# GpSimd takes a share of the spread copies in front of the depthwise convolutions

### Which function is being tuned?

```python
# focal block: three levels, kernels 3x3, 5x5, 7x7, each level feeds the next
for l, kw in enumerate((dw0_w, dw1_w, dw2_w)):
    ctx = gelu(dwconv(ctx, kw))
    ctx_all = ctx_all + ctx * gates[..., l:l + 1]
ctx_global = gelu(ctx.mean((1, 2), keepdims=True))
ctx_all = ctx_all + ctx_global * gates[..., FOCAL_LEVEL:FOCAL_LEVEL + 1]
...
# gated block: a fixed 3x3 filter, normalised over the image, gates the input of a 7x7 depthwise convolution
lt = _dwconv(c, kc, pad=1) + 0.5
m = jnp.mean(lt, axis=(2, 3), keepdims=True)
v = jnp.mean((lt - m) ** 2, axis=(2, 3), keepdims=True)
lt = (lt - m) * jax.lax.rsqrt(v + IN_EPS)
c = _dwconv(c * lt, conv_w, pad=KS // 2) + conv_b[None, :, None, None]
```

### What does the change do?

`shares` splits a bank's copies three ways. In front of the second focal level ScalarE, GpSimd and VectorE now take 4, 2 and 6 of the 12 (before: 5, 0, 7), in front of the third 5, 3 and 8 of the 16 (before: 6, 0, 10), in the gated stage 6, 3 and 7 of the 16 (before: 8, 0, 8). GpSimd waits on a semaphore after each copy, and does a bank's copies ahead of its product. TensorE waits for GpSimd's share as well.

```diff
-def shares(shifts, by_act):
+def shares(shifts, by_act, by_pool):
 
     every = [(c, s) for s in range(shifts) for c in range(CG)]
-    return {"act": every[:by_act], "dve": every[by_act:]}
+    return {"act": every[:by_act], "pool": every[by_act:by_act + by_pool], "dve": every[by_act + by_pool:]}
...
-        share = {1: shares(3, 5), 2: shares(4, 6)}
+        alone = ph.sem("alone")
+        share = {1: shares(3, 4, 2), 2: shares(4, 5, 3)}
...
+        def spread_alone(pool, level, bank):
+
+            pool.wait_ge(gelu_done, BANKS * level + bank + 1)
+            done = sum(BANKS * len(share[n + 1]["pool"]) for n in range(level)) + bank * len(share[level + 1]["pool"])
+            for n, (c, s) in enumerate(share[level + 1]["pool"]):
+                nc.gpsimd.tensor_copy(*spread_copy(lev[level + 1], gel[level], bank, c, s, FOCAL[level + 1][0] // 2)).then_inc(alone, 1)
+                pool.wait_ge(alone, done + n + 1)
...
+                            pe.wait_ge(alone, sum(BANKS * len(share[n]["pool"]) for n in range(1, level)) + (bank + 1) * len(share[level]["pool"]))
...
+                pool.wait_ge(cleared, 4)
                 pool.wait_ge(consts_in, 16 * 5)
                 for bank in range(BANKS):
-                    pool.wait_ge(gelu_done, bank + 1)
+                    wait_earlier(pool, gated, bank)
+                    spread_alone(pool, 0, bank)
                     nc.gpsimd.tensor_tensor(groups(acc, bank), groups(gel[0], bank), over_groups(0), ALU.mult).then_inc(gated, 1)
                 for bank in range(BANKS):
-                    pool.wait_ge(gelu_done, BANKS + bank + 1)
+                    if bank == 0:
+                        pool.wait_ge(gated, BANKS)
+                    wait_earlier(pool, early, bank)
+                    spread_alone(pool, 1, bank)
...
-        share = shares(4, 8)
+        alone = ph.sem("alone")
+        share = shares(4, 6, 3)
...
+        def spread_alone(pool, bank):
+
+            pool.wait_ge(gated, bank + 1)
+            for n, (c, s) in enumerate(share["pool"]):
+                nc.gpsimd.tensor_copy(*spread_copy(lev, cm, bank, c, s, PAD)).then_inc(alone, 1)
+                pool.wait_ge(alone, bank * len(share["pool"]) + n + 1)
...
                 pool.wait_ge(cleared, 2)
+                for bank in range(BANKS):
+                    spread_alone(pool, bank)
...
+                    pe.wait_ge(alone, (bank + 1) * len(share["pool"]))
```

### Where does the old version spend its time?

One profiled execution on the slowest core, in us unless ns is written; L12 is line 12 of the kernel. 1 busy time (PEld: TensorE's weight loads), 2 busy tenths in 40 slices (PEclk: granted clock), 3 DMA queues, 4 the chain that ended last, 5 costly groups with the idle time before them and its releaser, 6 DMA issues.

```text
span 733.8 us, 10361 instructions; the slowest of 8 cores (720.8 to 733.8 us)
## 1 busy us (share of the span) xinstructions
PE 574.7 (78%) x4052; PEld 308.4 (42%) x4052; DVE 524.2 (71%) x765; ACT 322.1 (44%) x427; POOL 359.4 (49%) x193
## 2 busy tenths in 40 slices
PE   0866638999873687898988978698985988898795
PEld 0555525665553652232332322233341334566564
DVE  3439923632149515999999999999999998776512
ACT  0329301332138136535773853663942834444331
POOL 4015122321000005699999999699997953221001
PEclk9985557998595869999999999899996899979969
DMA  7920071000010304982232985001020100000000
GB/s 152 238 60 6 16 201 31 1 1 0 24 33 2 88 0 141 234 205 55 86 93 68 220 195 148 29 29 59 29 58 29 26 0 2 1 2 12 13 1 21
DMA packets 28561, 47.88 MB, mean 65 GB/s; under 512 B 18185, under 2 KB 19330, under 8 KB 27586
## 3 DMA queue, kind: packets, MB, share of 16 engines
q1 hardware_dynamic: 28514, 47.23, 25.2%
HBM read 42.20 MB, written 5.01 MB: 64 GB/s over the span
## 4 chain that ended last, share of the span: by engine, by line
DVE 29%; issue 19%; PE 11%; ACT 4%; POOL 0%; DVEq 0%; ACTq 0%
DVE s_banks L1463 12%; DVE s_state L1474 10%; PE s_banks L1825 2%; PE s_banks L1242 1%; PE s_banks L1819 1%; PE s_banks L1280 1%; DVE w_bias L1631 1%; DVE w_peak L1969 1%; DVE s_c_rep L1965 1%; PE s_banks L1753 1%; DVE s_c_rep L1971 1%; ACT s_c_rep L1926 1%; PE s_banks L1733 1%; DVE w_w_n_part L133 1%; ACT s_decay L1362 1%
## 5 line engine op out<-in xcount | busy, mean ns | idle before, releaser
L1548 POOL TENSOR_TENSOR s_state<-s_state,s_c_rep 128x1024 f32<-128x1024 f32 x95 | 222.3, 2365 | 32.8 <-DVE s_state L1474 32.7
L1280 PE MATMUL s_banks<-s_state,ident 128*128 128x512 f32 x384 | 191.2, 630 | 0.9 <-POOL s_state L1548 0.9
L1474 DVE TENSOR_TENSOR_SCAN s_state<-s_decay,s_banks 128x1024 f32<-128x1024 f32 x75 | 171.5, 2287 | 2.8 <-ACT s_decay L1362 0.3
L1280 PEld LDWEIGHTS s_banks<-s_state,ident 128*128 128x128 f32 x384 | 74.7, 200 | 106.0 <-issue 81.6
L1362 ACT ACTIVATE s_decay<-s_dt,s_a_neg 128x1024 f32<-128x1024 f32 x75 | 85.3, 1143 | 41.1 <-DVE s_state L1474 40.7
L1463 DVE TENSOR_TENSOR s_banks<-s_dx,s_banks 128x1024 f32<-128x1024 f32 x75 | 90.7, 1209 | 6.9 <-PE s_banks L1231 5.0
L1237 PE MATMUL s_banks<-s_rows,s_sel 96*128 96x512 bf16 x138 | 44.4, 405 | 41.8 <-DVE s_state L1474 41.8
L1362 ACT ACTIVATE s_banks<-s_dt,s_a_neg 128x1024 f32<-128x1024 f32 x21 | 23.5, 1119 | 86.0 <-DVE s_state L1474 86.0
L1237 PEld LDWEIGHTS s_banks<-s_rows,s_sel 96*128 96x128 bf16 x138 | 11.7, 101 | 94.7 <-DVE s_state L1474 71.2
L1536 POOL TENSOR_TENSOR s_b_rep<-s_dx,s_b_rep 128x1024 f32<-128x1024 f32 x21 | 49.6, 2362 | 0.0
L1474 DVE TENSOR_TENSOR_SCAN s_state<-s_banks,s_b_rep 128x1024 f32<-128x1024 f32 x21 | 47.6, 2266 | 0.0
(11 more groups left out here) (229 smaller groups left out, 952.7 us busy)
## 6 DMA issues: line engine op xcount, KB each, us to landing
s_c_rep<-scratch_rows SPq DMA_DIRECT2D x120, 128.0 KB, 4.7
s_b_rep<-scratch_rows SPq DMA_DIRECT2D x84, 128.0 KB, 2.7
tw_chunk<-in_tw SPq DMA_DIRECT2D x5, 1152.0 KB, 19.6
tw_chunk<-in_tw SPq DMA_DIRECT2D x2, 1536.0 KB, 27.5
scratch_parts<-s_part SPq DMA_DIRECT2D x2, 768.0 KB, 4.0
scratch_rows<-s_rest SPq DMA_DIRECT2D x2, 512.0 KB, 3.1
x<-in_x SPq DMA_DIRECT2D x2, 384.0 KB, 4.3
scratch_mix<-b_acc SPq DMA_DIRECT2D x3, 256.0 KB, 2.7
```

Source lines behind the costliest of these rows:

```text
L1280: last = nc.tensor.matmul(ysum[:, half(h)], k.ident[:, :], state[:, t % RING, half(h)], start=(n == 0), stop=(n == NS - 1))
L1474: nc.vector.tensor_tensor_scan(state[:, t % RING, :], factor, term, 0.0, ALU.mult, ALU.add).then_inc(scanned, 1)
L1548: nc.gpsimd.tensor_tensor(state[:, t % RING, :], state[:, t % RING, :], c_rep[:, n, :], ALU.mult).then_inc(weighted, 1)
```

### How fast was the old version?

| | before |
|---|---|
| median of 3 runs (lowest to highest) | 749.11 us (731.82 to 749.15) |
| profiled execution: its own time | 735.9 us |
| profiled execution: span of the slowest core | 733.8 us |
| spans of the 8 cores | 720.8 to 733.8 us |
| busy: PE (TensorE) | 574.7 us, 78% |
| busy: DVE (VectorE) | 524.2 us, 71% |
| busy: ACT (ScalarE) | 322.1 us, 44% |
| busy: POOL (GpSimd) | 359.4 us, 49% |

### What was expected?

Copying engines were taken to bound both stretches: VectorE the first, ScalarE then VectorE the gated stage. About 3 us plus 1 to 2 us gave about +4 us, set down as 752 us against 749.11, range 733 to 758 us.

### Did it help?

Change in run time: +0.87%.

The changed kernel took 742.38 us (median of 18 runs, 738.30 to 756.95), the kernel before 735.84 us over 18 runs. Two of the three runs shown ahead of the prediction lie 13 us above that median, so 735.84 us is the figure to compare with. The ratio is 1.0087, with a 95% interval of 1.0061 to 1.0114: about 6.4 us slower (4.5 to 8.4). Executions fall into a fast and a slow state, and ratios here compare fast ones only, so that they need not equal the ratio of the two medians. The profiled execution took 738.78 us, with a span of 736.7 us; the mean span of its eight cores rose from 728.1 to 733.3 us.

A forecast was written before the change was run, and what follows sets the result against it.

The forecast's parts named there:

- GpSimd holds VectorE up: Spread copies: VectorE's copies stand still for about 0.77 of GpSimd's working time; a GpSimd copy estimated at 0.6 us.
- The focal stretch: First stretch of spread copies: VectorE saves 3.8 us, loses 6.9 us to 15 GpSimd copies; ends about 3 us later.
- The gated stage: Gated stage: ScalarE's copies (15.31 us) set the end; VectorE becomes the limit, 1 to 2 us later.
- The fetch in the store: First store of the gated stage: the prediction names no instruction fetch and gives it no time.
- The way to the other side: GpSimd's copies don't hold VectorE up: first stretch wins 3.8 us, gated stage about 3.5 us, time 742 us.
- The sum: Whole kernel: both stretches' delays pass through the barriers, about +4 us; predicted 752 us against 749.11 us before.

### Why the direction held and the sum did not

The main cause: GpSimd's copies hold VectorE's copies up, and in the gated stage VectorE's last copy releases the first output, on which a chain of stores and loads hangs. With only the gated stage changed the kernel took 743.32 us, 1.0113 times the kernel before (1.0038 to 1.0189; the lower two of its four executions lie some 3 us above it); with only the focal stretch changed 735.35 us, a ratio of 1.0001. With GpSimd's 9 gated copies left out, the first output came 13.53 us after the start of the gating instead of 16.43. (The start of the gating is the product of VectorE that normalises bank 0, the first output is bank 0's result after its convolution, and the last gate product below is the first one that uses the third bank's load.)

- **GpSimd holds VectorE up: right, its size too large.** The prediction let VectorE lose 0.77 of a GpSimd copy estimated at 0.6 us, 0.46 us for each. Measured: 0.31 us each in the focal stretch and 0.32 in the gated stage, of a GpSimd copy of 0.70 us. A fixed share of GpSimd's time does not fit both kinds of its work: a product or sum cost VectorE 1.01 of its 1.39 us in the kernel before (9.1 of 12.5 us for nine), a copy 0.32 of 0.70. Per instruction both cost VectorE 0.38 us less than their recorded time; that is read from two kinds only, and no run varied it. The Trainium skill's page "SBUF — State Buffer", section "Who interferes with whom", says that VectorE copies can contend with GpSimd for a shared pair of ports, whoever issues first keeping it for the whole instruction, and that ScalarE waits for nobody. The trace agrees on the taking of turns (a VectorE copy took up to 752 ns in the gated stage, 425 at most with GpSimd silent) and on ScalarE (630 ns a copy, 628 before). That only 0.32 of 0.70 us was lost is what was measured, and decides; how much of the 0.70 us is GpSimd's own waiting no run shows.
- **The focal stretch, forecast about 3 us later: 0.7 us.** Taking 9 copies off VectorE gave 3.9 us (forecast 3.8), and 15 GpSimd copies took 4.6 (forecast 6.9). The term was mis-sized by the price above.
- **The gated stage, forecast 1 to 2 us: this step failed.** It took ScalarE's last copy for the end of the stage and counted VectorE's new end from there. (Its own figures, some 18 us against 15.31, give 2.7 us and not 1 to 2.) By that count the change would have gained: VectorE's last copy now ends 14.96 us after its first starts, and ScalarE's 24 copies had taken 15.31. What sets the end is VectorE's last copy, before the change too: bank 0's output is next in VectorE's order, and three stores and loads follow it one by one. ScalarE's end had 3.0 us to spare. With one copy a bank moved from VectorE to ScalarE, ScalarE ended 1.9 us later and the last gate product started at 28.91 us instead of 29.07. Measured from VectorE's own old end, the change costs 3 x (0.97 - 0.43) = 1.6 us: 0.97 us lost to three GpSimd copies in a bank, 0.43 saved by one copy fewer. That is 16.43 instead of 14.83 us to the first output.
- **The fetch in the store: put at nothing.** TensorE's last convolution used to wait for ScalarE, 2.03 us after the first output starts; it now starts with that output, as both wait for VectorE. The 16 KB of instructions fetched about 1.8 us into the convolution then fall into the first store, and one of 16 DMA engines delivers its share late: the load behind the store is issued 4.64 us after the first output, 3.32 before. With VectorE made as late by copies of its own, but the convolution 0.92 us behind the output, the load came at 3.33 us and the last gate product 1.4 us later than before instead of 2.7 to 2.9. That kernel's ratio, 1.0027 (0.9996 to 1.0059), is too wide to split the time in the same way.
- **The way to the other side** (GpSimd's copies hold nobody up) did not come: without GpSimd's gated copies that stage ended 4.1 us earlier than with them (27.61 against 31.74 us to the last gate product).
- **The sum, forecast about +4 and set down as 752 against 749.11 us, or +2.9: measured +6.4 (4.5 to 8.4).** The direction held on the first step, that GpSimd's copies cost VectorE more than they save. The traces place 0.7 us in the focal stretch and 2.7 in the gated stage, 3.4 us in all. That this lies near the forecast +4 is luck: one part was too large by 2.3 us, the other too small and counted from the wrong engine. The other 3.0 us of the 6.4 are not settled. As means of the eight cores of the two profiled executions, the end of the gated stage took 9.40 us instead of 8.86 and the scan, from its first to its last scan instruction, 328.2 instead of 327.5, with nothing changed in either. The first goes with TensorE's granted clock there (0.50 on all eight cores after the change, higher on two of them before); no run isolated either. The absolute 752 us stood on the three runs seen then, of median 749.11 us.

### What carries over to other kernels?

Before you say which engine ends a stage, look for the transfer that the next step waits for, and follow it back to the instruction that released it and to what stands ahead of that instruction in its own engine's order. An engine with a later last instruction may have time to spare (here 3.0 us). Price help from GpSimd by what the helped engine gains per item, against what each item's GpSimd time takes from it: here 0.43 us saved per copy that VectorE gives up, 0.32 us lost per copy that GpSimd takes, and GpSimd took three for each that VectorE gave up in the gated stage.

### What did the runs show of the hardware that was not expected?

Blocks of 16 KB of instructions arrive while the kernel runs (32 packets on the profile's instruction queue, 33 once 160 TensorE instructions were added). They are carried by the DMA engines that carry the kernel's data: after the change, 64 of the first store's 1024 packets, one engine's share, start only after such a fetch has ended, on seven of the eight cores. One block holds up a store of 256 KB by 1.4 us when it falls inside: 4.69 us against 3.33 us to the load behind the store, at the same first output (16.43 and 16.45 us). The Trainium skill's page "Trainium Architecture — The Big Picture", section "The software stack", has the instruction streams carried into the engines when the program is loaded; in this trace packets of instructions also arrive during the span, and the trace decides.

A VectorE copy of 0.42 us loses 0.32 us to a GpSimd copy recorded at 0.70 us, while GpSimd's nine products and sums, 12.5 us long, had cost VectorE 9.1 us: 0.45 and 0.73 of the recorded time. One share does not serve for both; the two kinds differ in operation, inputs and partitions (32 against 128), and no run separates these.

The end of the gated stage goes with TensorE's clock. From the last gate product to the last addition the clock was 0.50 after the change, the lower level of 1.2 GHz, and all eight cores took 9.40 us. Before, six cores did, and two took 8.40 and 6.07 us, with the clock at 0.64 and 1.00. The row of the slowest core after shows window, length, busy us and instructions of PE, PEld, DVE, ACT and POOL, granted clock, DMA share and GB/s:

```profile
255.88:265.28 9.40, 8.13 (x38) 8.08 (x39) 4.26 (x4) 0.00 (x0) 0.00 (x0) 0.50 0.01 2
```

With ScalarE taking nine copies a bank and GpSimd none the clock was 0.74, part of it at 2.4 GHz, and the same work took 2 us less:

```profile
252.49:259.86 7.37, 6.22 (x40) 6.05 (x39) 4.26 (x4) 0.00 (x0) 0.00 (x0) 0.74 0.01 2
```
